# Where the last layer of a token tile stands between two tiles of a three-layer feed-forward network

### What does this kernel compute?

```python
# xn = layernorm(x); attention is a spectral form: fft, cumulative sum over tokens, inverse fft
x = x + attn(xn, Wq, Wk, Wv) + ffn(xn, ...)

def ffn(x, w1_w, w1_s, w2_w, w2_s, h1_w, h1_s, h2_w, h2_s, w3_w, w3_s):
    # D_IN, D_HID = 1024, 4096; _tlin(x, w, s) = einsum('bsi,oi->bso', x, w) * s; w is -1, 0 or 1
    h = jax.nn.silu(_tlin(x, w1_w, w1_s)) * _tlin(x, w2_w, w2_s)       # the gates
    h = jax.nn.gelu(_tlin(h, h1_w, h1_s), approximate=False)           # hidden layer 0
    h = jax.nn.gelu(_tlin(h, h2_w, h2_s), approximate=False)           # hidden layer 1
    return _tlin(h, w3_w, w3_s)                                        # the last layer
```

### What does the change do?

The list of steps gets the last layer of tile t-1 ahead of the gates of tile t, for t = 1, 2 and 3. The wait for the bf16 copy of the last layer's weights moves with the first step that reads them. The orders of the products, the buffers and the work of every step are as before.

```diff
         for t in range(1, NT_F):
+            add_last(t - 1)
             add_gates(t)
-            add_last(t - 1)
             add_hidden(t, 0)
             add_hidden(t, 1)
         add_last(NT_F - 1)
...
-                    if n == slab_no[16, 0]:
+                    if steps[g].kind == "first" and steps[g].index == (0, 0):
                         sync.wait_ge(d_cast["w3"], 16 * cast_n["w3"])
```

### Where does the old version spend its time?

The page is one execution under the profiler, slowest core; times in us unless marked ns, Lnnn a source line. Parts: engine busy times, 40 slices in busy tenths (PEclk is TensorE's granted clock), DMA queues, the critical chain, the costliest instruction groups (busy, mean ns, idle before and its releaser), DMA issues.

```text
span 5233.6 us, 96927 instructions; the slowest of 8 cores (5212.3 to 5233.6 us)
## 1 busy us (share of the span) xinstructions
PE 5139.7 (98%) x40675; PEld 4002.9 (76%) x40800; DVE 2463.0 (47%) x2977; ACT 1074.6 (21%) x1321; POOL 1230.3 (24%) x440
## 2 busy tenths in 40 slices
PE   8899999999999999999999999999999999999999
PEld 3688884444444468578888888888888888888888
DVE  6454442345444531046556412475565114666753
ACT  3222211233223211011211311112211211122121
POOL 0211100011111101026337100263362001633630
PEclk9999999999999999999999999999999999999999
DMA  6971112588888874244444544544445445444444
GB/s 154 142 117 41 40 57 99 162 267 267 275 252 271 268 233 154 101 150 154 153 148 152 170 145 157 175 154 151 149 153 170 143 157 177 154 149 150 154 154 146
DMA packets 187230, 845.19 MB, mean 161 GB/s; under 512 B 15024, under 2 KB 74416, under 8 KB 108208
## 3 DMA queue, kind: packets, MB, share of 16 engines
q1 hardware_dynamic: 156656, 704.76, 40.0%
q0 software_dynamic: 30144, 134.23, 11.1%
HBM read 729.88 MB, written 159.38 MB: 170 GB/s over the span
## 4 chain that ended last, share of the span: by engine, by line
PE 83%; DMA 8%; DVE 4%; ACT 2%; issue 2%; POOL 0%; DVEq 0%; SPq 0%; ACTq 0%; POOLq 0%
PE ps L1575 59%; PE ps L1443 9%; PE ps L1533 6%; PE ps L1509 4%; DMA HRAW<-h1c 3%; PE ps L1554 2%; DVE MADE L1070 2%; PE ps L1457 2%; DMA HRAW<-h2c 1%; DMA hmix<-MADE 1%; ACT CHUNK L1312 1%; DMA w1b<-w1c 1%; ACT REG L1380 1%; DMA XT<-x_ds 1%; DMA y<-STG 1%
## 5 line engine op out<-in xcount | busy, mean ns | idle before, releaser
L1575 PE MATMUL ps<-HL,SLAB 128*128 128x256 bf16 x29184 | 3195.6, 273 | 19.8 <-DVE STG L1139 11.0
L1575 PEld LDWEIGHTS ps<-HL,SLAB 128*128 128x128 bf16 x29184 | 2859.4, 98 | 356.0 <-issue 21.0
L1123 DVE TENSOR_TENSOR REG<-REG,ps 128x1024 f32<-128x1024 f32 x720 | 839.8, 1215 | 660.0 <-PE ps L1575 658.7
L858 POOL TENSOR_TENSOR TMP<-REG 128x2048 f32<-128x2048 f32 x126 | 572.7, 4545 | 2133.9 <-DVE HL L1090 1403.2
L1361 ACT CAST HL<-TMP 128x2048 bf16<-128x2048 f32 x126 | 239.0, 1897 | 1447.7 <-PE ps L1575 1129.7
L1533 PE MATMUL ps<-ACTH,CHUNK 128*128 128x512 bf16 x2007 | 521.7, 380 | 10.2 <-ACT CHUNK L1312 7.9
L1533 PE MATMUL ps<-ACTL,CHUNK 128*128 128x512 bf16 x2007 | 520.9, 380 | 2.2
L1090 DVE TENSOR_TENSOR HL<-TMP,HL 128x2048 bf16<-128x2048 f32 x126 | 369.6, 2933 | 231.7 <-ACT HL L1361 231.7
L858 POOL TENSOR_TENSOR TMP<-TMP,REG 128x2048 f32<-128x2048 f32 x90 | 446.8, 4965 | 12.9
L1533 PEld LDWEIGHTS ps<-ACTH,CHUNK 128*128 128x128 bf16 x2048 | 200.4, 98 | 251.6 <-issue 11.6
L1533 PEld LDWEIGHTS ps<-ACTL,CHUNK 128*128 128x128 bf16 x2048 | 200.6, 98 | 242.5 <-issue 1.6
(11 more groups left out here) (136 smaller groups left out, 2763.2 us busy)
## 6 DMA issues: line engine op xcount, KB each, us to landing
SLAB<-hmix SPq DMA_DIRECT2D x312, 1024.0 KB, 5.0
hmix<-MADE POOLq DMA_DIRECT2D x64, 1280.0 KB, 13.9
HRAW<-h1c SPq DMA_DIRECT2D x64, 1024.0 KB, 9.5
HRAW<-h2c SPq DMA_DIRECT2D x64, 1024.0 KB, 9.6
SLAB<-w3b SPq DMA_DIRECT2D x56, 1024.0 KB, 4.8
SLAB<-w1b SPq DMA_DIRECT2D x55, 1024.0 KB, 4.9
SLAB<-w2b SPq DMA_DIRECT2D x55, 1024.0 KB, 4.8
hmix<-CHUNK POOLq DMA_DIRECT2D x96, 256.0 KB, 14.0
```

Source lines behind the costliest of these rows:

```text
L858: gpsimd.tensor_tensor(TMP[m % 2][:], a, REG[st.src][:, b], ALU.add if sg > 0 else ALU.subtract,).then_inc(g_sum, 1)
L1123: vector.tensor_tensor(blk, blk, pair(g, h), ALU.add if sg > 0 else ALU.subtract,).then_inc(v_out, 1)
L1575: mm = tensor.matmul(dst, SLAB[buf][:, o, kc, :], HL[st.use % 3][:, k, kc], start=(k == 0 and kc == 0), stop=(k == 1 and kc == KC - 1))
```

### What were the times without the change?

| | |
|---|---|
| time, median of 3 runs | 5234.24 us (5230.06 to 5838.82) |
| time of the profiled execution | 5235.13 us |
| its span, slowest of 8 cores | 5233.6 us (5212.3 to 5233.6) |
| PE busy | 5139.7 us (98%) |
| PEld, DVE, ACT, POOL busy | 76%, 47%, 21%, 24% |
| PE L1575 (steps of tiles 1 to 3) | 3195.6 us busy, 19.8 us idle ahead of it |

### What was expected?

PE was taken to set the pace, with only about 20 us of waits from 1850 us to the end. Sum: 5234 + 61 - 7 + 4 + 4 = 5296 us, 1.2% slower; range 5280 to 5306 us.

### Faster or slower?

Slower: a run takes 1.1% more time than it did.

The changed kernel is slower: its time is 1.0113 of the time before, 95% interval 1.0089 to 1.0138. With the 5234.24 us of before that is 5293 us. The profiled execution took 5290.61 us, its span 5289.1 us, on eight cores 5275.4 to 5289.1 us. (Executions in which all cores of a die showed a lower granted TensorE clock, 0.84 to 0.90 against 0.99 in those of the changed kernel, are left out on both sides; with them in, the median of six is 5903.06 us, against 5359.48 us before.)

What follows compares the result with a forecast made beforehand.

Steps and rivals of the forecast that it cites:

- main term: Behind tiles 1 and 2, PE stands still 30.5 us for the HL of the last layer's first step, twice: +61 us.
- clock term: After 30 us of rest TensorE may resume at the lower clock; 2 us allowed each time, a guess: +4 us.
- The gates' waits for ACT: The gates' two waits for ACT go, as GELUs and table load no longer precede the first SiLU: 6.7 us won.
- The start of tile 0's last layer: Behind tile 0, the new first step needs the last chunk's GELU and its low part: +4 us.
- The waits for tile 0's staging buffer: Behind tile 0's last layer, 11.0 us for STG, a store and a load per bank, stay, now ahead of gates.

### Why was the prediction right in its main term and wrong in its clock term?

**The main cause.** Moving a tile's last layer directly behind its hidden layers made TensorE stand still for 31.0 us behind tile 1 and again behind tile 2, 62.1 us in all of a slow-down of about 60 us. The last product of the second hidden layer completes six of eight blocks at once, and ScalarE applies all 48 GELUs to them (19.2 us) before it casts the first block that the last layer needs. In the old order the 16 gate steps ran meanwhile. Letting ScalarE take the blocks in the order in which the last layer reads them and cast each directly behind its own eight GELUs, with nothing else moved, cut each wait to 15.3 us and the time from 1.0113 to 1.0058 of before; beginning the last layer with the two blocks that were already complete cut it to 4.2 to 4.4 us (1.0012 of before); and orders of products that complete the last blocks two at a time left none (0.9998).

**The step that failed.** The forecast allowed 4 us for a lower clock behind the two new waits, as something added. Measured, they added 0.4 us, because the short waits that they replaced had cost nearly as much clock; 1.4 us of low clock came instead behind the new wait ahead of tile 0's last layer, where the forecast had none. Both are worked out below.

**The wait behind tiles 1 and 2, forecast 61 us.** Measured 62.1. It was read from the kernel before, where the whole chain stands in the timeline although nobody waited for it: 6.9 us of additions after TensorE's last matmul, 19.3 us of GELUs, 4.2 us of cast and low part. In the changed kernel its start-to-start times were the same within 0.1 us; only TensorE's own start behind the low part (0.5 us each time) was missing from the forecast. The Trainium skill's page ScalarE: Activation LUTs, section What ACT_TABLE_LOAD costs, gives 280 ns + 0.833 ns per element for an ACTIVATE with one pointer operand (here the scale) and an overlap of about 93 ns back to back. Worked out from that page for 256 elements, 493 - 93 = 400 ns, an estimate; the trace agrees, with 19.24 us for 48, 401 ns each.

**The gates' waits for ACT, forecast 6.7 us saved.** Measured: gone in the changed kernel (6.7 us before), and back when only tile 0 had the new order. They were the end of this same chain, seen from the third gate step.

**The start of tile 0's last layer, forecast +4 us.** The forecast read 4 us from one core of the kernel before, where the last GELU had itself waited for VectorE (L1080) and ended 2.9 us behind TensorE's last chunk product. Where VectorE is not behind, GELU, cast and low part together take 2.5 us, and so it was on that core in the changed kernel. The wait was 2.5 to 2.8 us on five of eight cores, 3.9 to 4.4 us on the others (3.2 in the mean), and up to 9.6 us on one core of the kernel whose last layer began with the two complete blocks. On that core VectorE was still adding up weight sums when TensorE had finished its chunks at 1885.0 us, and the casts of the activations stand behind those sums:

```profile
1883.36 0.43 DVE L1070 TENSOR_TENSOR MADE<-CHUNK 128x512 bf16<-128x512 bf16 x1 [5.16 <-DMA hmix<-MADE]
...
1893.59 0.69 DVE L1080 TENSOR_TENSOR ACTL<-STG,ACTH 128x512 bf16<-128x512 f32 x1
...
1894.65 3.21 PE L1554 MATMUL ps<-ACTH,SLAB 128*128 128x512 bf16 x8 [9.62 <-DVE ACTL L1080]
```

VectorE had waited for the store of the last sums (5.16 us ahead of the first row). In the old order the gates of tile 1 followed here and needed none of it. With the new order behind tile 0 alone the part from the chunks' end to the end took 2.4 us longer than before.

**The waits for tile 0's staging buffer (STG, 11.0 us on one core), forecast unchanged.** 10.3 us before and 10.7 us after, in the mean of eight cores. They belong to the store and load between tile 0's outputs, and stayed though gates now follow in place of hidden layer 0. A wait of 2.0 us for VectorE (L1121) behind them was not named in the forecast, and is gone in the changed kernel.

**The clock, guessed at 2 us per wait, 4 us in all.** The guess held for the price of one wait and failed in what it was added to. These rows give the stretch, then busy times of PE, PEld, DVE, ACT and POOL, PEclk (granted clock), DMA share and GB/s; the first two rows are of the changed kernel behind its wait of 31.0 us, the next two of the kernel before behind its wait of 3.4 us:

```profile
3007.00:3011.00 4.00, 3.14 (x15) 2.20 (x16) 4.00 (x3) 1.60 (x1) 0.00 (x0) 0.50 0.01 4
3011.00:3015.00 4.00, 4.00 (x31) 3.22 (x29) 0.80 (x1) 0.00 (x0) 0.00 (x0) 0.77 0.00 0
```

```profile
3007.00:3011.00 4.00, 3.80 (x19) 2.73 (x20) 3.23 (x8) 1.41 (x4) 0.00 (x0) 0.50 0.30 121
3011.00:3015.00 4.00, 4.00 (x29) 3.25 (x28) 0.00 (x0) 0.00 (x0) 0.00 (x0) 0.75 0.00 0
```

TensorE resumes at 0.50 of its clock in both, the level of 1.2 GHz, and is back at 1.00 (2.4 GHz) within 8 us. The 76 steps that follow took, in the changed kernel, in the kernel before, and on another core of the kernel before (core 3), where the clock stayed at 1.00 behind the same short wait (last row, columns as above):

```profile
3007.86 1064.53 PE L1575 MATMUL ps<-HL,SLAB 128*128 128x256 bf16 x9728 [31.04 <-DVE HL L1090]
```

```profile
3007.20 1064.94 PE L1575 MATMUL ps<-HL,SLAB 128*128 128x256 bf16 x9728 [3.38 <-ACT REG L1371]
```

```profile
3005.03 1062.13 PE L1575 MATMUL ps<-HL,SLAB 128*128 128x256 bf16 x9728 [3.37 <-ACT REG L1371]
```

```profile
3005.00:3009.00 4.00, 3.97 (x37) 3.59 (x38) 3.11 (x8) 1.24 (x4) 0.00 (x0) 1.00 0.22 86
```

Against the 1062.13 us at full clock, the low clock cost 2.4 us behind 31 us of rest and 2.8 us behind 3.4 us. For the second wait the measure is core 5 before, where the clock stayed up too and 82 steps took 1145.97 us, 13.97 us each. Over both waits the low clock cost a core 4.2 us in the mean of eight in the changed kernel and 3.8 us before. The long waits replaced short ones of nearly the same price. The Trainium skill, in TensorE: Matmul & The Clock Gate, section What's actually happening, has the clock at one of two levels, the low one being the default that activity releases. The rows agree: 0.50, then 1.00, with 0.75 and 0.77 where a stretch of 4 us holds both.

**The sum, forecast 5296 us.** The measured ratio gives 5293 us, inside the range of 5280 to 5306 us, and the two executions that it rests on took 5290.61 and 5294.12 us. From the chunks' end to the end, in the mean of eight cores: +62.1 for the new waits, +3.2 ahead of tile 0's last layer, -6.7 for the gates, +0.4 for STG, -0.6 for smaller waits make +58.4; measured +60.6. The 2.2 us between are low clock, but for 0.1 us. Tile 0's last layer took 110.3 to 110.5 us on all eight cores before; behind its new wait it took 111.9 to 112.2 us on seven cores and 110.5 on the eighth, 1.4 us more in the mean. Behind the two long waits the clock cost 0.4 us more than behind the gates' waits that they replaced, and behind the waits for STG 0.3 us more. That the sum came within 3 us of the measurement is in part luck: the clock term was 3.6 us too high, and it made up for the 1.4 us behind tile 0 and the 1.1 us of TensorE's starts that were missing.

### What carries over to other kernels?

Before two stages are put next to each other, read in the old trace how long the first stage's results go on being finished after TensorE's last matmul; the whole price of the new order stood there, hidden beneath the stage between. An engine that works its list in order delivers the first block only when everything queued ahead is done, so the order in which blocks are completed, post-processed and consumed has to be chosen together: here that order alone was worth the whole 62 us. And an experiment that moves only one engine's queue is the cleanest proof of such a wait.

### What did the runs show of the hardware?

TensorE's clock fell after a wait of only 2.5 us on one core, and did not fall after the same wait on another. In the changed kernel, around the wait of 2.53 us that ended at 1899.33 us on core 2 (columns as above):

```profile
1899.00:1900.00 1.00, 0.67 (x4) 0.34 (x5) 0.00 (x0) 0.00 (x0) 0.00 (x0) 1.00 1.03 401
1900.00:1901.00 1.00, 1.00 (x4) 0.38 (x3) 0.00 (x0) 0.00 (x0) 0.00 (x0) 0.53 0.98 418
1901.00:1902.00 1.00, 1.00 (x3) 0.30 (x2) 0.00 (x0) 0.00 (x0) 0.00 (x0) 0.50 1.08 451
...
1904.00:1905.00 1.00, 1.00 (x6) 0.49 (x5) 0.00 (x0) 0.00 (x0) 0.00 (x0) 1.00 0.02 8
```

Core 6 of the same execution, behind a wait of 2.53 us that ended at 1899.40 us:

```profile
1900.00:1901.00 1.00, 1.00 (x6) 0.48 (x5) 0.00 (x0) 0.00 (x0) 0.00 (x0) 1.00 0.93 123
1901.00:1902.00 1.00, 1.00 (x7) 0.41 (x6) 0.00 (x0) 0.00 (x0) 0.00 (x0) 1.00 1.12 176
1902.00:1903.00 1.00, 1.00 (x6) 0.47 (x5) 0.00 (x0) 0.00 (x0) 0.00 (x0) 1.00 0.97 254
```

On core 2 it fell only when TensorE was already working again: 1.00 until 1900, 0.50 at 1901, 1.00 again at 1904. A wait nine times as long as another cost no more clock, 2.4 us behind 31 us against 2.8 behind 3.4 us, and behind such a wait of 3.4 us it cost nothing on two of the sixteen occasions in the kernel before (two waits on eight cores). So whether a wait of 2.5 to 3.4 us costs clock was not settled by its length alone in these traces; each of the sixteen waits of 31 us cost 1.7 to 2.5 us.
